# The causal mask of three attentions: from a TensorE product to the VectorE operation that finds the row maximum

## What was changed

The fourth product is gone. For causal units the maximum becomes one operation over the used columns, in place in PSUM: it adds a table, negates the result, writes it back, and accumulates the row minimum, which is the negated maximum; a semaphore increment stands before it. The exponential then reads the negated scores with a scale of -1. The table holds 384 columns of zeros and the 128 x 128 mask, and its last columns are used. It is loaded as float32 (128 x 512) in place of the two bf16 tables (128 x 128 each).

```diff
-    def scores(self, pe, u, par, t, q, k, mask=None):
+    def scores(self, pe, u, par, t, q, k):
...
-        ins = split_product(pe, bank[:, 0:w], q, (k[0][:, 0:w], k[1][:, 0:w]), True, mask is None)
-        if mask is not None:
-            ins = pe.matmul(bank[:, t * P:(t + 1) * P], mask[0], mask[1], start=False, stop=True, skip_group_check=True)
-        ins.then_inc(self.scored.sem, 1)
+        split_product(pe, bank[:, 0:w], q, (k[0][:, 0:w], k[1][:, 0:w]), True, True).then_inc(self.scored.sem, 1)
 
     def maximum(self, dve, u, par, t):
         dve.wait_ge(self.scored.sem, self.scored.at(4 * u + t + 1))
-        dve.tensor_reduce(self.negmax[:, 4 * par + t:4 * par + t + 1], self.S[t % 2][:, 0:self.used(t)], AX_X, ALU.max,
-                          negate=True).then_inc(self.maxed.sem, 1)
+        negmax, part = self.negmax[:, 4 * par + t:4 * par + t + 1], self.S[t % 2][:, 0:self.used(t)]
+        if self.causal:
+            dve.sem_inc(self.masking.sem, 1)
+
+            dve.tensor_tensor_reduce(out=part, in0=part, in1=self.below[:, SEQ - self.used(t):SEQ], scale=-1.0,
+                                     scalar=BIG, op0=ALU.add, op1=ALU.min, accum_out=negmax).then_inc(self.maxed.sem, 1)
+        else:
+            dve.tensor_reduce(negmax, part, AX_X, ALU.max, negate=True).then_inc(self.maxed.sem, 1)
...
         act.activation(self.prob[par][:, t, 0:self.used(t)], self.S[t % 2][:, 0:self.used(t)], ACT.Exp, bias=bias[:, n],
-                       accum_out=self.rowsum[:, n]).then_inc(self.exped.sem, 1)
+                       scale=-1.0 if self.causal else 1.0, accum_out=self.rowsum[:, n]).then_inc(self.exped.sem, 1)
...
-        "eye16": np.eye(P).astype(bf16),
-        "mask16": above.astype(bf16),
+        "below": np.concatenate([np.zeros((P, SEQ - P), np.float32), above], axis=1),
```

More of the change, by code:

```diff
@@ L10 @@
 F32R = mybir.dt.float32r
-BF16 = mybir.dt.bfloat16
 ALU = mybir.AluOpType
@@ L24 @@
 THETA = 10000.0
+BIG = 3e38
 class Count:
@@ L202, with __init__ @@
 class Attention:
-    def __init__(self, c, ctx, name, causal):
-        self.c, self.causal = c, causal
+    def __init__(self, c, ctx, name, causal, below=None):
+        self.c, self.causal, self.below = c, causal, below
         sb = lambda n, s, dt=F32: c.sb(ctx, f"{name}_{n}", s, dt)
@@ L228, in __init__ @@
         self.cleared = sem("cleared")
+        self.masking = sem("masking")
     def width(self, t):
@@ L922, in __init__ @@
         self.kcos, self.ksin = sb("kcos", [P, SEQ]), sb("ksin", [P, SEQ])
-        self.eye16, self.mask16 = sb("eye16", [P, P], BF16), sb("mask16", [P, P], BF16)
+        self.below = sb("below", [P, SEQ])
         self.wq_raw = [sb(f"wq_raw{n}", [P, KT, P]) for n in range(4)]
@@ L936, in load @@
         sp.dma_start(self.wk_raw[:, :, :], self.cols("L0_ffn_Wk", 0)).then_inc(self.wk_in.sem, 16)
-        for dst, src in ((self.kcos, "gqa_kcos"), (self.ksin, "gqa_ksin"), (self.eye16, "eye16"),
-                         (self.mask16, "mask16"), (self.cos, "gqa_cos"), (self.sin, "gqa_sin")):
+        for dst, src in ((self.kcos, "gqa_kcos"), (self.ksin, "gqa_ksin"), (self.below, "below"),
+                         (self.cos, "gqa_cos"), (self.sin, "gqa_sin")):
             sp.dma_start(dst[:, :], c.dram[src]).then_inc(self.tables.sem, 16)
@@ L973, in gqa_phase @@
         sem = lambda n, k=0: c.sem(ctx, f"{name}_{n}", k)
-        a = Attention(c, ctx, name, causal=True)
+        a = Attention(c, ctx, name, True, first.below)
         X = c.ps(ctx, f"{name}_X")
         acc = [c.ps(ctx, f"{name}_acc{n}") for n in range(2)]
-        cos, sin, kcos, ksin, eye16, mask16 = first.cos, first.sin, first.kcos, first.ksin, first.eye16, first.mask16
+        cos, sin, kcos, ksin = first.cos, first.sin, first.kcos, first.ksin
         wq_raw, wo_raw, wk_raw, wv_raw = first.wq_raw, first.wo_raw, first.wk_raw, first.wv_raw
@@ L1179, in scores @@
             a.scores(pe, 16 * gg + v, v % 2, t, (q_hi[v % 4][:, t * P:(t + 1) * P], q_lo[v % 4][:, t * P:(t + 1) * P]),
-                     (k_hi[:, b * SEQ:(b + 1) * SEQ], k_lo[:, b * SEQ:(b + 1) * SEQ]), (eye16[:, :], mask16[:, :]))
+                     (k_hi[:, b * SEQ:(b + 1) * SEQ], k_lo[:, b * SEQ:(b + 1) * SEQ]))
         def before(g, u, n):
@@ L1263, in _ @@
                 out_done.open(pe)
-                pe.wait_ge(tables.sem, tables.at(96))
+                pe.wait_ge(tables.sem, tables.at(80))
                 pe.wait_ge(a.cleared.sem, a.cleared.at(4))
@@ L1355, in _ @@
                 a.clear_unseen(dve)
-                dve.wait_ge(tables.sem, tables.at(96))
+                dve.wait_ge(tables.sem, tables.at(80))
                 for job in FIRST[:-1]:
@@ L1411, in _ @@
                     s.open(pool)
-                pool.wait_ge(tables.sem, tables.at(96))
+                pool.wait_ge(tables.sem, tables.at(80))
                 wk_lo_split(pool, 0)
@@ L1822, in mha_phase @@
         sem = lambda n, k=0: c.sem(ctx, f"{name}_{n}", k)
-        a = Attention(c, ctx, name, causal=True)
+        below = sb("below", [P, SEQ])
+        a = Attention(c, ctx, name, True, below)
         X = [c.ps(ctx, f"{name}_X{n}") for n in range(3)]
         acc = X[1:3]
-        eye16, mask16 = sb("eye16", [P, P], BF16), sb("mask16", [P, P], BF16)
         w_raw = a.prob[0][:, :, :].rearrange("p a b -> p (a b)").rearrange("p (k m) -> p k m", k=KT)
@@ L1894, in scores @@
                      (qk_hi[rows, q, t * P:(t + 1) * P], qk_lo[rows, q, t * P:(t + 1) * P]),
-                     (qk_hi[rows, k, :], qk_lo[rows, k, :]), (eye16[:, :], mask16[:, :]))
+                     (qk_hi[rows, k, :], qk_lo[rows, k, :]))
         def values(pe, b, h, kts):
@@ L1933, in _ @@
                 sp.dma_start(wo[:, :, :], c.dram["mha_wo"].rearrange("(k p) m -> p k m", p=P)).then_inc(loaded.sem, 16)
-                sp.dma_start(eye16[:, :], c.dram["eye16"]).then_inc(loaded.sem, 16)
-                sp.dma_start(mask16[:, :], c.dram["mask16"]).then_inc(loaded.sem, 16)
+                sp.dma_start(below[:, :], c.dram["below"]).then_inc(loaded.sem, 16)
             @block.tensor
@@ L1947, in _ @@
                 pe.wait_ge(v_kept.sem, v_kept.at(TILES))
-                pe.wait_ge(loaded.sem, loaded.at(80))
+                pe.wait_ge(loaded.sem, loaded.at(64))
                 pe.wait_ge(w_lo_done.sem, w_lo_done.at(KT))
@@ L1970, in _ @@
                 a.open(act, "act")
-                act.wait_ge(loaded.sem, loaded.at(80))
+                act.wait_ge(loaded.sem, loaded.at(64))
                 for kt in range(KT):
@@ L2069, in consts @@
 def consts():
-    bf16 = np.dtype("bfloat16")
     cos, sin = rotary(128)
```

## What the kernel has to compute

```python
# plain attention
att = jnp.einsum('bhtd,bhsd->bhts', q, k) / jnp.sqrt(jnp.asarray(hd, x.dtype))
mask = jnp.triu(jnp.full((T, T), neg, dtype=att.dtype), k=1)
w = jax.nn.softmax(att + mask, axis=-1)
z = jnp.einsum('bhts,bhsd->bhtd', w, v)
...
# grouped-query attention
scores = jnp.einsum('bqhd,bkhd->bhqk', q, k) / jnp.sqrt(jnp.float32(HD))
scores = jnp.where(causal[None, None], scores, jnp.float32(-1000000000.0))
attn = jax.nn.softmax(scores, axis=-1)
o = jnp.einsum('bhqk,bkhd->bqhd', attn, v).reshape(B, S, NH * HD) @ Wo
...
x = x + latent(layernorm(x)); x = x + grouped(layernorm(x))
x = x + plain(layernorm(x)); x = x + grouped(layernorm(x))
```

## Where the time went without the edit

| what | value |
|---|---|
| time, median of 3 runs (lowest to highest) | 2792.73 us (2791.89 to 2794.61) |
| span of the profiled execution | 2789.5 us |
| TensorE busy, share of the span | 2492.5 us, 89% |
| VectorE busy | 1888.9 us, 68% |
| ScalarE busy | 1517.3 us, 54% |
| GpSimd busy | 1313.9 us, 47% |

### Profiler output for the unedited kernel

How to read it: one execution, slowest core, us unless ns; L and a number is a source line. 1 busy time by engine, 2 the same in 40 slices (tenths; PEclk the granted TensorE clock), 3 DMA queues, 4 the chain that set the end, 5 groups by cost and what they waited for, 6 DMA issues and landing times. The chain is left out here.

```text
span 2789.5 us, 53429 instructions
## 1 busy us (share of the span) xinstructions
PE 2492.5 (89%) x14664; PEld 2080.2 (75%) x14664; DVE 1888.9 (68%) x4001; ACT 1517.3 (54%) x3747; POOL 1313.9 (47%) x1354
## 2 busy tenths in 40 slices
PE   5999999589899999879996999869989899969998
PEld 2788888468778887668885676657877777858887
DVE  5788888567777777645555556657777777745555
ACT  2566666366667676533332545456767676723333
POOL 2666666256556575322323333245756566513332
PEclk8999999799999999989998798879999999979999
DMA  1000000100000000023331000000000000013332
GB/s 33 13 9 12 10 11 9 49 22 11 10 24 13 20 14 1 13 83 107 109 111 39 1 2 0 28 25 20 17 19 18 19 15 3 1 38 111 111 106 88
DMA packets 103927, 93.98 MB, mean 34 GB/s; under 512 B 12274, under 2 KB 93474, under 8 KB 103716
## 3 DMA queue, kind: packets, MB, share of 16 engines
q1 hardware_dynamic: 103716, 91.49, 10.6%
HBM read 90.14 MB, written 1.32 MB: 33 GB/s over the span
## 5 line engine op out<-in xcount | busy, mean ns | idle before, releaser
L273 POOL TENSOR_TENSOR f0g_prob<-f0g_prob,f0g_rinv 128x128 f32<-128x128 f32 (+3 forms) x256 | 218.2, 852 | 207.3 <-DVE f0g_rinv L266 207.2
L273 POOL TENSOR_TENSOR f1g_prob<-f1g_prob,f1g_rinv 128x128 f32<-128x128 f32 (+3 forms) x256 | 217.7, 850 | 207.7 <-DVE f1g_rinv L266 207.7
L260 ACT ACTIVATE f1g_prob<-f1g_S,f1g_negmax 128x128 f32<-128x128 f32 (+3 forms) x256 | 136.0, 531 | 135.3 <-DVE f1g_negmax L250 135.1
L260 ACT ACTIVATE f0g_prob<-f0g_S,f0g_negmax 128x128 f32<-128x128 f32 (+3 forms) x256 | 136.0, 531 | 135.1 <-DVE f0g_negmax L250 134.9
L1676 POOL TENSOR_TENSOR f1e_scaled<-f1e_gate,f1e_weight 128x512 f32<-128x512 f32 x66 | 85.1, 1290 | 240.2 <-ACT f1e_gate L1663 237.3
L1676 POOL TENSOR_TENSOR f0e_scaled<-f0e_gate,f0e_weight 128x512 f32<-128x512 f32 x66 | 85.1, 1290 | 240.1 <-ACT f0e_gate L1663 237.2
L273 POOL TENSOR_TENSOR a_prob<-a_prob,a_rinv 128x512 f32<-128x512 f32 x128 | 133.1, 1040 | 130.7 <-DVE a_rinv L266 127.9
L298 DVE TENSOR_TENSOR f1g_pt_lo<-f1g_T,f1g_pt_hi 128x128 fp32r<-128x128 f32 (+3 forms) x256 | 123.6, 483 | 65.8 <-ACT f1g_pt_hi L292 65.5
L298 DVE TENSOR_TENSOR f0g_pt_lo<-f0g_T,f0g_pt_hi 128x128 fp32r<-128x128 f32 (+3 forms) x256 | 123.6, 483 | 65.5 <-ACT f0g_pt_hi L292 65.2
L273 POOL TENSOR_TENSOR b_prob<-b_prob,b_rinv 128x128 f32<-128x128 f32 (+3 forms) x128 | 91.7, 719 | 136.0 <-DVE b_rinv L266 135.9
L292 ACT CAST f0g_pt_hi<-f0g_T 128x128 fp32r<-128x128 f32 (+3 forms) x256 | 109.7, 429 | 53.4 <-PE f0g_T L280 49.7
(11 more groups left out here) (425 smaller groups left out, 9753.6 us busy)
## 6 DMA issues: line engine op xcount, KB each, us to landing
f0e_weight<-w_table SPq DMA_DIRECT2D x33, 512.0 KB, 3.6
f1e_weight<-w_table SPq DMA_DIRECT2D x33, 512.0 KB, 3.6
f0g_wq_raw<-in_L_ffn_Wq SPq DMA_DIRECT2D x32, 128.0 KB, 2.3
f0g_wo_raw<-in_L_ffn_Wo SPq DMA_DIRECT2D x32, 128.0 KB, 2.1
f0m_raw<-in_L_ffn_Wg SPq DMA_DIRECT2D x32, 128.0 KB, 2.1
f0m_raw<-in_L_ffn_Wu SPq DMA_DIRECT2D x32, 128.0 KB, 2.2
f0m_raw<-in_L_ffn_Wd SPq DMA_DIRECT2D x32, 128.0 KB, 2.2
f1g_wq_raw<-in_L_ffn_Wq SPq DMA_DIRECT2D x32, 128.0 KB, 2.3
```

The lines of the kernel that those rows point to most:

```text
L260: act.activation(self.prob[par][:, t, 0:self.used(t)], self.S[t % 2][:, 0:self.used(t)], ACT.Exp, bias=bias[:, n], accum_out=self.rowsum[: ...
L273: pool.tensor_tensor(part, part, self.rinv[:, n].broadcast_to([P, w]), ALU.mult).then_inc(self.normed.sem, 1)
```

## Forecast, written ahead of the run

The prediction took TensorE to bound the grouped-query stages: at most 640 x 0.07 = 45 us saved, a third to a half given back through later maxima, a gain near 25 us, hence 2767 us, range 2740 to 2835.

## Measured

New time over old: 1.0114, so slower.

The kernel after takes 2824.01 us (median of 4 runs, 2823.39 to 2827.7) against 2792.74 us before: a ratio of 1.0114, 95% interval 1.0099 to 1.0128. The change made it slower by some 31 us. The profiled execution has a span of 2822.0 us.

A forecast was written before the change was run, and what follows sets the result against it.

The forecast's parts named there:

- In the two grouped-query stages TensorE sets the pace.: Grouped-query stages: TensorE, busy for 557.77 of 608 us against VectorE's 455.47, bounds them, so removing its work shortens them.
- At most 45 us of TensorE's time were to leave the path.: Masked attentions: 640 mask products, each a slot of 0.07 us on TensorE, fall away, at most 45 us.
- What VectorE's longer work costs.: Grouped-query stages: some 31 us more VectorE work each; later maxima give back a third to a half of the 45 us.
- The way to a slower kernel that the prediction named: Grouped-query stages: fused operation takes twice 484 ns, stage about 650 us, kernel about 2860 us; chance of slower 0.25.
- The plain attention: Masked attention with 128 of the 640 mask products: up to 128 x 0.07 = 9 us expected to be gained.

## Review

### Why the prediction was wrong

The main cause: in the grouped-query stages a ring between VectorE and ScalarE sets the time of a unit (one head of one batch entry). VectorE finds a tile's maximum, ScalarE takes the exponential with it, VectorE inverts the row sum and goes on to the next maximum, and each waits for the other. The change lengthened that ring by 0.30 us per unit (8.46 to 8.76 us in one unit read from the traces; 28 of the first stage's units, of 8.3 to 8.55 us each, grew by 0.25 to 0.32 us), 18 us in each of two stages, where the whole kernel lost 31 us. What it took off TensorE was worth almost nothing there: with the mask product simply left out and nothing in its place, the stages took 603.2 and 603.1 instead of 605.0 and 604.8 us, and the kernel 2791.89 us (ratio 0.9994, interval 0.998 to 1.0008).

- **"In the two grouped-query stages TensorE sets the pace."** This step failed. It was argued from busy time, 557.77 of 608 us against VectorE's 455.47. Before the change TensorE hardly stood still in such a unit: its rows come round in 8.36 us without a wait in the profile (797.74 to 806.10), next to 8.46 us for VectorE's. But leaving 0.28 us of TensorE's work out per unit shortened the unit by only 0.01 us. VectorE's idle time in it consists of waits for ScalarE, and ScalarE's in a stage mostly of waits for VectorE's maximum (134.9 of 192 us). Two engines that wait for each other can set the time with a quarter or a third of it idle (VectorE was busy for 453.33 and ScalarE for 412.81 of 605 us), and no busy share shows that. After the change the TensorE time that was saved stands in the profile as a wait for VectorE to read the output bank: 28.9 us in the first stage, against 7.9 before.
- **At most 45 us of TensorE's time were to leave the path.** The slot of 0.07 us per mask product was read rightly: with the products left out TensorE's busy time fell by 17.4 us in the first stage, close to 256 x 0.07 = 18 us. It was off the path in the grouped-query stages. Put back on top of the changed kernel, the products left those stages at 623.4 us each, against 623.1 and 622.5 us without them.
- **What VectorE's longer work costs.** The prediction put 31 us more work on VectorE in each stage, from an estimate of 0.1 to 0.15 us per operation that no row stood behind, and let a third to a half of the 45 us be given back, 15 to 22 us in all. The work came out smaller and its price larger. The pass takes 494 ns instead of 484 and VectorE's busy time grew by 15 us per stage (453.33 to 468.31 in the first), half the estimate; but each stage grew by 18 us, 36 us for the two. Two pieces make it. One is the semaphore increment in front of the pass: it shows only where the instruction ahead is short, a reciprocal of 0.16 us, and moves the next start from 0.10 to 0.22 us behind it. Put alone into the kernel before, it lengthened the stages by 5.6 and 6.1 us; moved ahead of the reciprocal, with its wait, in the changed kernel, it gave 9.2 and 7.5 us back. The other is that the maximum arrives later, 0.51 instead of 0.44 us after the start of the pass at 256 columns and 0.79 instead of 0.72 at 512; in the trace an accumulator read of 0.13 us now writes it. Twice per unit, that is some 8 us per stage; the changed kernel with the increment moved keeps 8.9 and 10.2 us over before. This share is read from rows and a remainder, not from a run of its own.
- **The way to a slower kernel that the prediction named**, with a chance of 0.25, was a fused pass of twice the reduction's length. It did not occur (494 ns), so where the prediction allowed for the right direction it did so for a wrong reason, and that 2824 us still lies within its 2740 to 2835 us is luck. The sum of that way does not come out either: two stages of 650 instead of 608 us make 2877 us, not 2860.
- **The plain attention** was expected to gain up to 128 x 0.07 = 9 us. In the profiled executions it went from 253.8 to 251.1 us, both at a granted clock of 0.86. With its mask products in place it took 253.8, 244.7 and 257.0 us at 0.86, 0.90 and 0.85 in three kernels, so it moves by more than the whole forecast gain as the clock does. If its span goes as one over the clock, span times clock is 218 to 220 us in these three and 216 us in the three without the products (251.1, 243.2 and 254.6 us at 0.86, 0.89 and 0.85): an estimated gain of some 3 us, from single executions with a clock of two digits. It stays unsettled.

On the accumulator read, the Trainium skill ("VectorE: DVE Perf Modes", section "Two Vector instructions with no wait between them") says that an operation that also writes out its accumulator is two instructions, the main one and an accumulator read. The trace agrees: VectorE has 4641 instead of 4001 instructions, 640 more, one for each fused maximum.

### What to carry to other kernels

Before a slot is taken off the busiest engine, lay one period of the loop out in order of time on every engine and ask what each idle stretch waits for: two engines that hand work to each other several times per period can set the time while each is idle for a quarter of it or more, as VectorE and ScalarE did here. On such a ring count latency, from the start of an operation to the start of what needs its result, and the distance to the next start, not the operation's duration. And leave the work out altogether once, with nothing in its place: here that run took 2791.89 us against 2792.84 us, so moving the work elsewhere had little to win.

### What the runs showed of the hardware

- An increment of a semaphore as an instruction of its own, carrying the wait, cost 0.12 us behind a reciprocal of 0.16 us (0.10 to 0.22 us from start to start) and nothing behind an addition of 0.69 us (0.61 us from start to start with and without it, medians of 43 units).
- A fused add, negate and minimum over PSUM, written back in place, took nearly the reduction's time (494 against 484 ns on average); the exponential that waits for its scalar result started 0.07 us later (0.51 against 0.44 us behind the start of the pass at 256 columns).
- Ten executions of the kernel without mask products differed by 22 us (2776.91 to 2799.03), with mean granted clocks between 0.941 and 0.950. The grouped-query stages ran at 0.98 to 0.99 in every trace, the plain attention at 0.85 to 0.90.
